# Moving the shared expert of a mixture-of-experts layer behind the routed blocks

### What does this kernel compute?

```python
x = x + tanh(g_xattn[0]) * attention(layernorm(x), ctx, ctx, mask, Wq, Wk, Wv, Wo, 16)
x = x + tanh(g_ffn[0]) * moe(layernorm(x))

# moe(x):
shared = (silu(x @ shared_gate.T) * (x @ shared_up.T)) @ shared_down.T
probs = sigmoid(x @ router_w.T + routing_bias)
scores, indices = top_k(probs, 2)
scores = scores / sum(scores, -1)
combined = sum over the two experts e of a row: score_e * ((silu(x @ gate_w[e]) * (x @ up_w[e])) @ down_w[e])
return shared + combined
```

### What was edited?

The two units of the shared expert that ran early, and their down-projection, move behind the last block, beside the other two; all four use Silu on ScalarE and one multiplication on VectorE, where the early two used Tanh and two VectorE operations. The values of group 15 go to a bank of their own (`proj_k`). ScalarE instead of VectorE copies the outputs of groups 14 and 15 and the second half of the transposed probabilities of group 15. The last out-projection is done in two halves of four chunks. The routing exponential of step 2 stands two exponentials later on ScalarE. On GpSimd the last reciprocal root stands ahead of a count. All four loads of `ys` are issued by SyncE.

```diff
+        shared_banks = [(o_bank, misc), (proj_bank["q"], proj_bank["k"]), (s_bank[0], s_bank[1]), (o_bank, misc)]
+        d_bank = [pt_bank[0], proj_bank["q"]]
+        o_of = {15: proj_bank["k"]}
 # SyncE
-            load_y(sp, 0)
-            load_y(sp, 2)
+            for n in range(4):
+                load_y(sp, n)
 # TensorE
+            def out_project_half(b, use, half):
+                pe.wait_ge(ot_ready, 2 * b + 1 + half)
+                if not half:
+                    pe.wait_ge(misc_free, use)
+                for c in range(4 * half, 4 * half + 4):
+                    mm = pe.matmul(misc[:, 0:P], oT[:, half, c % 4, :], wo_sb[:, c, :],
+                                   start=(c == 0), stop=(c == CHUNKS - 1))
+                if half:
+                    mm.then_inc(misc_done, 1)
...
-            def gate_up(half, c):
+            def shared_pass(unit, part):
+                half, c = unit // 2, unit % 2
                 tok = slice(half * 512, (half + 1) * 512)
+                at_col = SHARED + part * I_FFN + c * P
+                cols = slice(at_col, at_col + P)
+                mm = three_pass(shared_banks[unit][part][:], gu_hi[:, cols], gu_lo[:, cols], xn2T_hi[:, tok], xn2T_lo[:, tok])
+                if part:
+                    mm.then_inc(gu_done, 1)
...
             out_project(B - 2, use)
-            values(14, last, 2)
+            transposes(15, 3)
             pe.wait_ge(ez_ready, 3)
             ranks(2)
-            transposes(15, 3)
+            values(14, last, 2)
+            values(15, last, 3)
+            out_project_half(B - 1, use + 1, 0)
+            x2_transposes(3)
+            out_project_half(B - 1, use + 1, 1)
+            logits(3)
             pe.wait_ge(gulo_ready, EXPERTS)
             pe.wait_ge(ttr_done, 8 * GROUPS)
-            gate_up(0, 0)
-            x2_transposes(3)
-            values(15, last, 3)
-            out_project(B - 1, use + 1)
-            logits(3)
-            gate_up(0, 1)
             pe.wait_ge(table_ready, 1)
             experts = {n: block_expert(n) for n in range(2)}
-            pe.wait_ge(h_done, 1)
-            stay_warm(3)
+            stay_warm(5)
             x2_transposes(LAST)
             pe.wait_ge(ez_ready, 4)
             ranks(3)
+            stay_warm(2)
+            logits(LAST)
             stay_warm(4)
-            logits(LAST)
-            stay_warm(2)
...
             block_transpose(1)
-            stay_warm(4)
             pe.wait_ge(in_down, 16)
-            down_step(0)
             pe.wait_ge(ez_ready, LAST + 1)
             ranks(LAST)
...
-                else:
-                    pe.wait_ge(xglo_ready, BLOCKS)
-                    gate_up(1, 0)
...
                 block_hidden_transpose(n)
-            pe.wait_ge(hid_ready, BLOCKS)
-            gate_up(1, 1)
+            pe.wait_ge(xglo_ready, BLOCKS)
+            shared_pass(0, 0)
             block_down(BLOCKS - 1, experts[BLOCKS - 1])
+            shared_pass(0, 1)
             pe.wait_ge(counts_read, 2)
+            for unit in range(1, 4):
+                if unit == 3:
+                    pe.wait_ge(h_done, 1)
+                for part in range(2):
+                    shared_pass(unit, part)
+            down_step(0)
             down_step(1)
 # ScalarE
             exps(15, 3, 0)
-            route_exp(2)
-            exps(15, 3, 1)
+            exps(15, 3, 1, lambda: route_exp(2))
             copy_pt(14, 2)
             copy_pt(15, 3)
-            gate_tanh(0)
+            copy_pt_late(15, 3)
+            copy_o(14, 2)
+            copy_o(15, 3)
             x2_split(3)
             route_exp(3)
-            gate_tanh(1)
...
-            silu(0)
             block_y(BLOCKS - 1)
-            silu(1)
-            for i in range(IN_FLIGHT):
-                act.wait_ge(y_out[i], 16 * len(range(i, BLOCKS, IN_FLIGHT)))
-            load_y(act, 1)
-            load_y(act, 3)
+            for unit in range(4):
+                silu(unit)
 # VectorE
-            run(choice, 3)
+            run(choice, 1)
             recips(15, 3, (1,))
             finish(choice)
...
-            copy_o(14, 2)
             place(2)
             first_table = table_steps(0)
             run(first_table, 1)
-            copy_pt(15, 3)
             finish(norm)
-            gate_hidden(0)
-            copy_o(15, 3)
+            finish(first_table)
             x2_lo(3)
-            finish(first_table)
             add_attention(B - 1, use + 1)
...
-            gate_hidden(1)
...
-            choice = choose_steps(LAST)
-            run(choice, 2)
+            finish(choose_steps(LAST))
             block_lo(0)
-            run(choice, 1)
             block_lo(1)
-            finish(choice)
...
-            run(last_table, 1)
-            add_shared(0)
-            run(last_table, 2)
+            run(last_table, 3)
...
-            hidden(0)
             block_hidT(BLOCKS - 1)
-            hidden(1)
-            add_shared(1)
-            dve.wait_ge(acc_done, 2)
+            for unit in range(4):
+                hidden(unit)
+            add_shared(0)
...
             for n in range(4):
                 tiles = slice(2 * n, 2 * n + 2)
+                if n == 2:
+                    add_shared(1)
+                dve.wait_ge(acc_done, 1 + n // 2)
 # GpSimd
             scatter(2)
+            rstd_second(B - 1)
             count_chosen(2)
-            rstd_second(B - 1)
```

More of the change, by code:

```diff
@@ L145, in build @@
         misc = bank("misc")
-        g_bank = [[s_bank[0], pt_bank[0]], [o_bank, s_bank[0]]]
-        u_bank = [[s_bank[1], pt_bank[1]], [misc, s_bank[1]]]
-        d_bank = [pt_bank[1], proj_bank["q"]]
+        shared_banks = [(o_bank, misc), (proj_bank["q"], proj_bank["k"]), (s_bank[0], s_bank[1]), (o_bank, misc)]
+        d_bank = [pt_bank[0], proj_bank["q"]]
+        o_of = {15: proj_bank["k"]}
         route_bank = [misc, misc, proj_bank["q"], proj_bank["q"], proj_bank["k"]]
@@ L191, in build @@
         guhi_ready, gulo_ready = sem("guhi_ready"), sem("gulo_ready")
-        gu_done, silu_done, h_done, gate_done = sem("gu_done"), sem("silu_done"), sem("h_done"), sem("gate_done")
+        gu_done, silu_done, h_done = sem("gu_done"), sem("silu_done"), sem("h_done")
         d_done, acc_done = sem("d_done"), sem("acc_done")
@@ L378, in values @@
                 pe.wait_ge(pt1_free, g + 1)
-                if not (isinstance(g, int) and g == 0):
+                if g and g not in o_of:
                     pe.wait_ge(ot_ready, g)
@@ L383, in values @@
                         h = 8 * half + 2 * j + odd
-                        mm = pe.matmul(o_bank[DK * odd:DK * (odd + 1), j * P:(j + 1) * P],
+                        mm = pe.matmul(o_of.get(g, o_bank)[DK * odd:DK * (odd + 1), j * P:(j + 1) * P],
                                        v_sb[i][:, h * DK:(h + 1) * DK], probsT[:, half, 2 * j + odd, :],
@@ L627, in block_hidden_transpose @@
                     pe.wait_ge(hidT_ready, n)
-                else:
-                    pe.wait_ge(h_done, 2)
                 for c in range(2):
@@ L638, in block_down @@
                     pe.wait_ge(y_ready, n)
-                else:
-                    pe.wait_ge(acc_done, 1)
                 for c in range(2):
@@ L696, in copy_v, with exps @@
                 act.copy(v_sb[i][:, 0:512], proj_bank["q"][:]).then_inc(q_free, 1)
-            def exps(g, r, u):
+            def exps(g, r, u, between=None):
                 for l in range(4 * u, 4 * u + 4):
+                    if between and l == 4 * u + 2:
+                        between()
                     act.wait_ge(ttr_done, 8 * g + l + 1)
@@ L707, in copy_pt, with copy_pt_late, copy_o @@
                 act.copy(probsT[:, r % 2, 0:4, :].rearrange("p h q -> p (h q)"), pt_bank[0][:]).then_inc(pt0_free, 1)
+            def copy_pt_late(g, r):
+                act.wait_ge(t_done, 2 * g + 2)
+                act.copy(probsT[:, r % 2, 4:8, :].rearrange("p h q -> p (h q)"), pt_bank[1][:]).then_inc(pt1_free, 1)
+            def copy_o(g, r):
+                act.wait_ge(o_done, g + 1)
+                act.copy(oT[:, r % 2, :, :].rearrange("p c q -> p (c q)"), o_of.get(g, o_bank)[:]).then_inc(ot_ready, 1)
             def x2_split(r):
@@ L791, in _, with silu @@
                 exps(g + 6, 2, 1)
[L793 to L800, removed]
+            def silu(unit):
+                act.wait_ge(gu_done, unit + 1)
+                if unit >= 2:
+                    act.wait_ge(h_done, unit - 1)
+                act.activation(silu_sb[:, unit % 2, :], shared_banks[unit][0][:], ACT.Silu).then_inc(silu_done, 1)
             copy_pt(13, 1)
@@ L1152, in _, with hidden @@
                 recips(g + 6, 2, (1,))
[L1154 to L1162, removed]
+            def hidden(unit):
+                dve.wait_ge(silu_done, unit + 1)
+                dve.tensor_tensor(h_sb[:, unit // 2, unit % 2, :], silu_sb[:, unit % 2, :], shared_banks[unit][1][:], ALU.mult).then_inc(h_done, 1)
```

### What does the profiler show before the change?

How to read it: one execution, slowest core, us unless ns; L and a number is a source line. 1 busy time by engine, 2 the same in 40 slices (tenths; PEclk the granted TensorE clock), 3 DMA queues, 4 the chain that set the end, 5 groups by cost and what they waited for, 6 DMA issues and landing times.

```text
span 183.4 us, 4679 instructions
## 1 busy us (share of the span) xinstructions
PE 164.4 (90%) x1426; PEld 140.4 (77%) x1426; DVE 128.5 (70%) x609; ACT 107.1 (58%) x399; POOL 110.5 (60%) x145
## 2 busy tenths in 40 slices
PE   7899889999999999999999999699889999998500
PEld 7777669997889997789997889499567888877400
DVE  1789788559887659786869799977846666664234
ACT  4658997378679378678459684224346666662100
POOL 3675799837795726876346785754445666666200
PEclk9999999999999999999999999999999999999975
DMA  5899993800000000001000100113032222210063
GB/s 164 266 381 395 417 403 152 348 0 18 2 4 14 2 4 14 31 4 44 4 0 0 35 17 15 33 46 87 30 76 62 74 79 64 79 57 21 0 229 114
DMA packets 11095, 17.34 MB, mean 95 GB/s; under 512 B 2075, under 2 KB 6945, under 8 KB 10944
## 3 DMA queue, kind: packets, MB, share of 16 engines
q1 hardware_dynamic: 9216, 14.06, 22.3%
q0 software_dynamic: 1280, 2.20, 3.7%
q10 hardware_dynamic: 576, 0.79, 1.2%
HBM read 9.99 MB, written 7.51 MB: 95 GB/s over the span
## 4 chain that ended last, share of the span: by engine, by line
PE 68%; DVE 11%; ACT 7%; DMA 6%; POOL 3%; issue 2%; SPq 1%; POOLq 0%; DVEq 0%; ACTq 0%
PE misc L395 9%; PE o_bank L384 7%; PE s_even L359 7%; PE pt L642 6%; PE pt L369 5%; PE proj_q L316 3%; ACT probs L701 3%; PE proj_k L316 3%; PE proj_q L318 2%; PE proj_q L317 2%; PE proj_k L318 2%; PE pt L631 2%; PE proj_k L317 2%; DMA probs<-ys 2%; DVE probs L907 2%
## 5 line engine op out<-in xcount | busy, mean ns | idle before, releaser
L701 ACT ACTIVATE probs<-probs,negmax 128x128 f32<-128x128 f32 x128 | 49.9, 393 | 8.3 <-DVE negmax L907 8.3
L1298 POOL TENSOR_TENSOR probs<-probs,rinv 128x512 f32<-128x512 f32 x32 | 33.2, 1048 | 23.6 <-DVE rinv L921 23.4
L1406 POOL DMA_INDIRECT ys<-probsT,xg x23 | 22.6, 983 | 18.1 <-issue 10.7
L701 ACT ACTIVATION_READ_ACCUMULATOR probs<-probs,negmax 128x1 f32 x128 | 24.3, 190 | 0.0
L1328 POOL DMA_INDIRECT xs<-xrow,slot x16 | 16.3, 1018 | 7.8 <-issue 4.0
L907 DVE CUSTOM_DVE_ANT_0 probs<-s_even,mask 128x128 f32<-128x128 f32 x64 | 18.0, 281 | 3.5 <-issue 3.5
L369 PE MATMUL pt<-ident_sb,probs 128*128 128x128 f32 x128 | 17.5, 277 | 1.6 <-POOL probs L1298 1.1
L359 PE MATMUL s_odd<-kT,qT 64*128 64x128 f32 x128 | 18.5, 285 | 0.0
L359 PE MATMUL s_even<-kT,qT 64*128 64x128 f32 x128 | 18.5, 284 | 0.0
L907 DVE CUSTOM_DVE_ANT_0 probs<-s_odd,mask 128x128 f32<-128x128 f32 x64 | 18.2, 284 | 0.0
L384 PE MATMUL o_bank<-probsT,v 128*64 128x128 f32 x256 | 17.5, 279 | 0.0
(11 more groups left out here) (269 smaller groups left out, 449.5 us busy)
## 6 DMA issues: line engine op xcount, KB each, us to landing
xs<-pad SPq DMA_DIRECT2D x5, 858.0 KB, 6.2
xg<-xs SPq DMA_DIRECT2D x23, 66.0 KB, 1.9
down_sb<-down SPq DMA_DIRECT2D x1, 1152.0 KB, 9.3
gu_raw<-gu SPq DMA_DIRECT2D x3, 256.0 KB, 5.5
wk_raw<-wkT SPq DMA_DIRECT2D x2, 256.0 KB, 3.8
wq_raw<-wqT SPq DMA_DIRECT2D x2, 256.0 KB, 4.9
mask<-mask SPq DMA_DIRECT2D x8, 64.0 KB, 1.8
wv_raw<-wvT SPq DMA_DIRECT2D x2, 256.0 KB, 6.1
```

The lines of the kernel that those rows point to most:

```text
L701: e = act.activation(probs[:, r, l, :], probs[:, r, l, :], ACT.Exp, bias=negmax[:, r, l:l + 1], scale=-1.0, accum_out=rowsum[:, r, l:l + 1])
L1298: pool.tensor_tensor(quad, quad, rinv[:, r, 4 * u:4 * u + 4].unsqueeze(2).to_broadcast([P, 4, P]), ALU.mult).then_inc(norm_done, 1)
L1406: pool.indirect_dma_start(out=ys, out_offset=bass.IndirectOffsetOnAxis(ap=xg[n % IN_FLIGHT][:, P:P + 1].bitcast(U32), axis=0), in_=y_sb[n ...
```

### How long did it take before?

| | before |
|---|---|
| median of three runs | 185.9 us (185.58 to 186.17) |
| the profiled execution: time, span | 185.26 us, 183.4 us |
| TensorE matmul busy | 164.4 us, 90% of the span |
| VectorE busy | 128.5 us, 70% |
| ScalarE busy | 107.1 us, 58% |
| GpSimd busy | 110.5 us, 60% |
| mean granted TensorE clock | 0.982 |

### Faster or slower?

Run time went down by 2.3%.

| | before | after |
|---|---|---|
| median of ten runs | 186.04 us (185.58 to 187.32) | 182.49 us (180.83 to 184.63) |
| ratio, 95% interval | | 0.9768 (0.973 to 0.9807) |
| the profiled execution: time, span | 185.26 us, 183.4 us | 180.99 us, 179.1 us |
| TensorE matmul busy in the span | 164.4 us | 165.3 us |
| mean granted TensorE clock | 0.982 | 0.995 |

The kernel became 3.5 us faster by the medians, and 4.3 us by the two profiled executions. The gains by medians and by profiles differ because the executions of the changed kernel fall into two sets by granted clock: of twelve, six have a mean of 0.992 to 0.996 and take 180.8 to 181.6 us, and six have 0.963 to 0.974 and take 182.5 to 184.6 us.

A forecast was written before the change was run, and what follows sets the result against it. TensorE and the routing chain were taken to bound the kernel; 2.9 us (1.7 and 1.2) ahead of the late rows plus 1.2 us at the end made 4.1 us: 181.8 us, range 180.2 to 183.9 us.

The forecast's parts named there:

- The out-projection 3 us earlier: Ahead of the last out-projection: removing shared-expert work from the chain, including two gate-hidden passes of VectorE, ends it about 3 us earlier.
- GpSimd lets only 1.7 us of that through: At the last tile's reciprocal root on GpSimd, behind four scatters: only 1.7 us of the earlier out-projection is gained there.
- Another 1.2 us because the last ranks wait only for their choice: At the last ranks, with shared down-projection directly ahead of them gone: 1.2 us more, moving late rows and blocks about 2.9 us.
- The end: Behind the last block's down-projection: the whole shared expert and additions end at 179.7 us, against 180.95 us, 1.2 us gained.
- the last block's down-projection 1.9 us sooner: At the last block: without two passes and the hidden step, its down-projection and the gathers of y come about 1.9 us sooner.
- The way to no gain: Between last out-projection and first block: TensorE's clock halves, some three blocks lose 1.5 us each, 186.3 us; chance of slower 0.04.

### Why was the prediction right, and where it was not?

The kernel went from 186.04 to 182.49 us, ratio 0.9768 (0.973 to 0.9807); 181.8 us had been predicted. The main cause is that the last routing steps, on which all but the first five blocks wait, finish earlier: the first late block's transpose on TensorE moved from 135.76 to 132.11 us, 3.65 us, of which 3.13 us reach the last block. Of the 3.65 us, 1.58 us come with the work that moved away and 2.07 us with the new order ahead of the blocks. The end gave 1.14 us more. About half of the executions give up to 3.3 us of this back to a lower granted clock, which is why the median gained 3.5 us and not the 4.3 us of the two profiles.

**The out-projection 3 us earlier, because VectorE no longer computes the gating of the early shared units: right in size, wrong in its cause.** VectorE adds the last attention output at 117.90 instead of 120.89 us, 2.99 us sooner. But with the shared expert moved and the old order of the head (the work ahead of the blocks) kept, the out-projection began at 119.03 us, against 118.80 us before: the gating had run while VectorE would otherwise have waited for TensorE's values, and without it VectorE waited 1.58 us there. This is the step of the prediction that failed. What brings the out-projection forward is the new order, in which the values of the last group have a bank of their own, ScalarE makes the copies and the out-projection runs in halves; which of these parts pays was not separated. That the size came out is luck.

**GpSimd lets only 1.7 us of that through: right.** The moments of the last tile were ready at 118.80 us, but the reciprocal root started at 119.91 us, directly behind the fourth scatter. The last tile's normalised row came at 120.85 instead of 122.80 us, 1.95 us sooner.

**Another 1.2 us because the last ranks wait only for their choice, and not for the shared down-projection: right in kind, too small.** Their matmuls moved from 128.40 to 124.77 us, 3.63 us, so this term was 1.7 us. With the shared expert moved and the old order kept they stood at 126.94 us, 1.46 us sooner than before: here the removal of the down-projection does pay, with VectorE's choice put ahead. With the 1.95 us the term makes the 3.65 us at the late rows, not 2.9 us. Half a microsecond is lost again on the way through the blocks: from the first late transpose to the last block's gate and up matmul it took 28.48 us, 27.96 us before.

**So the credit was misplaced.** The prediction booked most of the head's gain to the removal of shared work. With the shared expert moved but the old order of the head kept, the kernel took 184.47 us (ratio 0.9903): 1.6 of the 3.5 us. The other 2.0 us come with the new order. In the kernel before, only taking the early units out brought nothing at all in the median (187.42 us, ratio 1.0011): they had filled TensorE's waits, and without them the granted clock stood at 0.50 from 120 us on in the traced execution. The one execution of nine with a mean clock of 0.977 took 184.55 us.

**The end: 1.2 us forecast, 1.14 us measured, but the sum does not add up and the bound is another.** The prediction had the last block's down-projection 1.9 us sooner relative to the blocks (measured: 1.78 us) and behind it seven passes, two down-projections and five additions. Its terms, 8.7, 0.7 and 1.6 us from 167.5 us on, end at 178.5 us, or at 179.2 us with that down-projection itself, and not at the 179.7 us that it states; by its own terms it should have forecast 1.7 to 2.4 us of gain here. From the start of the down-projection to the end of the last addition it measured 12.18 us, as the stated 12.2 us, made up otherwise: one shared down-projection and not two stands ahead of the first addition, and from there VectorE takes 4.85 us (two additions of the shared expert and eight of y), not 2.3 us. Nor is all of it on the path: with half of those matmuls left out the changed kernel took 181.12 us, no less than its own executions at full clock, and VectorE's first addition of y stood at 172.67 us against 172.63 us. With half of them out the end is bounded by the y rows' way out and back; the whole shared expert just fits into it. The gain is that of the earlier last down-projection, and the work moved behind it cost some 0.2 us at most for the half that was left out. That the sum agreed is luck.

The four loads of y had been split over two queues and now come from one, which takes 1.75 us for their issue instead of some 0.8 us on each of two. From the first issue to the first addition it is 3.82 us in the kernel with half of the shared expert left out, where VectorE only waits for them, against 4.11 us before: no loss. The Trainium skill, "Trainium Kernel Development and Optimization", section "Key Constraints", says that the queues share the same DMA engines and that several of them save only issue time; these numbers agree.

**The way to no gain: it came, smaller.** The prediction named a fall of the clock ahead of the first block and priced it at 4.5 us. By their mean clocks half the executions show such a fall. In the one that was traced, a further execution of the changed kernel, TensorE had waited 0.61 and 0.86 us between 118 and 121.3 us, and its clock was at 0.50 from 122 to 132 us; the execution took 184.25 us, 3.3 us more than the one at full clock. The Trainium skill, "TensorE: Matmul & The Clock Gate", Part 1, calls the lower clock the default, which activity lifts; the traces agree in so far as the falls read here follow waits of TensorE, but the kernel with the shared expert moved and the old order kept had longer waits at 115 to 120 us (1.99 and 0.79 us) and kept a clock of 1.00 there in its trace, and the changed kernel itself had the same waits in an execution at full clock (0.61 and 0.87 us) as in the one that fell. So the waits alone do not tell when it falls; what else decides is open.

The warm-up matmuls, which only keep TensorE busy, are no simple remedy. Ten more of them held all executions at 0.991 or above and gave 181.60 us. None of them at all gave 181.51 us: by the mean clocks it then fell in every execution, but in the traced one it stood at 0.50 from about 122 to 129 us only, while the blocks would soon have waited for late rows anyway, and this cost 0.57 us at the first late block. With the eleven that the change keeps, the traced fall began at the same place and lasted to 132 us, and the warm-up matmuls themselves, at half rate, stood 0.9 us longer ahead of the first block. Why it ended later there is open.

### What carries over to other kernels?

Before work is moved off a chain, ask what its engine would do in its place: here VectorE's gating stood in a wait, and taking it away brought the out-projection forward by nothing, while the down-projection stood directly ahead of the last ranks, and taking it away brought them forward by 1.46 us. Work that fills TensorE's waits can also hold the clock up: taking it out alone gave 187.42 us, moving it with the old order 184.47 us, with an order that shortened the waits 182.49 us. Behind the last producer of a round trip through memory, work cost almost nothing here as long as it fitted into that trip; find the length by leaving the work out once. When two kernels' medians differ by less than their traces, look at the granted clock of each execution before the order of the instructions.

### What was unexpected of the hardware?

A clock of 0.50 that began at 122 us cost 0.57 us at the first late block where it lasted some 7 us, and 3.3 us of the whole span where it lasted 10 us: it counted where it reached into the blocks that are bounded by TensorE. Executions of one kernel at nearly the same mean clock still differed by 2 us (180.6 us at 0.995, 182.6 us at 0.997); the clock explains only a part of the spread. The gather of the first late block, issued at 132.26 us in one kernel and at 132.36 us in another that differed only in warm-up matmuls on TensorE, let TensorE start 2.9 us after its issue in the first and 1.8 us in the second.
